# Attention A: head rows selected by zero-one products on TensorE, and two weight loads issued by ScalarE

### What is the reference?

```python
# x: (4, 512, 256); 16 heads; q and k of a head: 8 rows "sem" and 8 rows "geo" (with rope)
x = x + attn_a(layernorm(x))     # causal softmax attention, 16 heads of 16 rows, v of 16
x = x + ffn(layernorm(x))        # weights quantised to -1, 0, 1 by their mean absolute value
x = x + attn_b(layernorm(x))     # 16 heads, relu-squared attention with gates
x = x + ffn(layernorm(x))

def attn_a(x):
    q = concat([split(x @ Wq_sem.T), rope(split(x @ Wq_geo.T))], -1)
    k = concat([split(x @ Wk_sem.T), rope(split(x @ Wk_geo.T))], -1)
    scores = where(causal, (q @ k^T) / sqrt(16), -inf)
    return softmax(scores) @ v @ Wo.T
```

### What does the change do?

Zero-one matrices (`sel`) are built by GpSimd from the identity. For each group, TensorE multiplies the high and the low parts of the projections by them, so that the stacked rows of two heads of q or of one head of k appear in a PSUM bank; six banks are filled for each group, two products each. ScalarE copies five of them into `qs` and `ks`, VectorE the sixth, adding a one (`kones`) in the rows that carry the maxima. A tile of `qs` now holds two heads. `transpose_max` becomes four products of 128 columns that put the maxima into the right rows of the bank, and `max_out` copies four rows of 512 columns into `qs` without a transfer. The 24 row transfers and 8 transfers of maxima go, as do the fills of `qs` and `ks`; `parts` has three buffers and no longer lies in `U`. The two loads of the query and key weights are issued by ScalarE at its start, not by SyncE after x. The order of TensorE and of ScalarE is changed: the last projection, the values and the selections stand between the first scores, and the three sums of the feed-forward weights on ScalarE come after heads 3, 5 and 8.

The diff, cut to its core (unchanged lines are mostly left out):

```diff
@@ -34,7 +34,7 @@
-KROWS = 3 * DH
+KROWS = 6 * DH
...
@@ -116,12 +116,15 @@
-        parts = U[:, 5632:9728].rearrange("p (g a t) -> p g a t", g=NG, a=2)
-        qs = sa("qs", [P, NG, GH, S], F32R)
-        ks = sa("ks", [P, NG, GH, S], F32R)
+        qs = sa("qs", [P, PIECES, S], F32R)
+        ks = sa("ks", [P, H, S], F32R)
+        sel = sa("sel", [P, 2, 6, P], F32R)
+        sel_q, sel_k = sel[:, :, 0:2, :], sel[:, :, 2:6, :]
+        m2 = sa("m2", [P, TB, P], F32R)
+        parts = sa("parts", [P, 3, 2, S], F32R)
...
@@ -218,10 +221,12 @@
-        PJ_BANKS = ((2, 3), (4, 5), (6, 7), (0, 1))
+        PJ_BANKS = ((2, 3), (4, 5), (6, 7), (2, 3))
+        TILES = 6
+        SEL_BANKS = ((0, 1, 2, 3, 0, 1), (0, 1, 7, 0, 1, 7), (0, 1, 7, 0, 1, 7), (0, 1, 3, 0, 1, 3))
+        SEL_ON_DVE = 5
-        STACKED = 6 * 16
...
@@ -284,8 +291,6 @@
-            for k in range(KD):
-                sp.dma_start(wqk_raw[:, k * 768:(k + 1) * 768], wqk[k * P:(k + 1) * P, :]).then_inc(wqk_in[k], 16)
...
@@ -296,19 +301,9 @@
-            sp.wait_ge(ks_warm, 1)
-            sp.wait_ge(ks_ones, 1)
-            sp.wait_ge(qs_zero, 2)
-            for g in range(NG):
-                sp.wait_ge(pj_hi, g + 1)
-                for s, slot in ((0, 0), (1, 1), (0, 2), (1, 0)):
-                    stack_row(sp, g, s, slot, 0)
-                sp.wait_ge(pj_lo, g + 1)
-                for s, slot in ((0, 1), (1, 2)):
-                    stack_row(sp, g, s, slot, 1)
...
@@ -346,7 +341,7 @@
-            pool.memset(ks[:, 2:NG, :, :].bitcast(F32), 1.0).then_inc(ks_ones, 1)
+            pool.memset(sel[:, :, :, :].bitcast(F32), 0.0).then_inc(sel_zero, 1)
...
@@ -360,6 +355,25 @@
+            rows = ident.rearrange("p (s i c h) -> p s c h i", s=2, c=2, h=2)
+            def slot(left, at):
+                return left[:, :, at * 2 * DH:(at + 1) * 2 * DH]
+            pool.wait_ge(ident_in, 16)
+            pool.wait_ge(sel_zero, 1)
+            for part, at in ((0, 0), (0, 1), (1, 2)):
+                pool.tensor_scalar(slot(sel_q[:, part], at).rearrange("p c (h i) -> p c h i", h=2), rows[:, 0],
+                                   1.0, None, ALU.mult).then_inc(sel_set, 1)
+            for part, at in ((0, 0), (1, 1), (0, 2)):
+                for hh in range(2):
+                    pool.tensor_scalar(slot(sel_k[:, part].rearrange("p (c h) m -> p h c m", h=2)[:, hh], at)[:, :, hh * DH:(hh + 1) * DH],
+                                       rows[:, 1, :, hh, :], 1.0, None, ALU.mult).then_inc(sel_set, 1)
+            pool.tensor_scalar(ident_r[:, :], ident, 1.0, None, ALU.mult).then_inc(sel_set, 1)
+            pool.tensor_tensor(kones[:, :], ident[:, KROWS:KROWS + PIECE], ident[:, KROWS + PIECE:KROWS + 2 * PIECE],
+                               ALU.add).then_inc(sel_set, 1)
...
@@ -480,11 +493,9 @@
+            for k in range(KD):
+                act.dma_start(wqk_raw[:, k * 768:(k + 1) * 768], wqk[k * P:(k + 1) * P, :]).then_inc(wqk_in[k], 16)
-            act.wait_ge(warm_set, 2)
-            for i in range(2):
-                act.activation(qs[:, 2 * i:2 * i + 2].rearrange("p k h t -> p (k h t)"), zero[:, :].broadcast_to([P, 2 * GH * S]),
-                               ACT.Copy).then_inc(qs_zero, 1)
...
@@ -515,28 +526,47 @@
             act.activation(woa_hi[:, :, :].rearrange("p k c -> p (k c)"), woa_raw, ACT.Copy).then_inc(wa_hi, 1)
-            for g in range(NG):
+            def parts_high(g):
                 act.wait_ge(pj_rot, g + 1)
-                act.activation(parts[:, g, 0].bitcast(F32R), rot[:, g % 2, 1], ACT.Copy).then_inc(pj_hi, 1)
-                if g in (1, 2):
-                    sum_weights(g - 1)
+                if g == 3:
+                    act.wait_ge(sel_mm, TILES)
+                act.activation(parts[:, g % 3, 0], rot[:, g % 2, 1], ACT.Copy).then_inc(pj_hi, 1)
+            def stack(g, first, n):
+                for i in range(first, first + n):
+                    act.wait_ge(sel_mm, TILES * g + i + 1)
+                    pair, r = divmod(i, 3)
+                    src = bank[SEL_BANKS[g][i]]
+                    if r:
+                        act.activation(ks[:, GH * g + 2 * pair + r - 1, :], src, ACT.Identity, bias=kones[:, r - 1:r]).then_inc(sel_act, 1)
+                    else:
+                        act.activation(qs[:, 2 * g + pair, :], src, ACT.Copy).then_inc(sel_act, 1)
+            def max_out(q):
+                act.wait_ge(m_tr, q + 1)
+                act.wait_ge(p1_red, 3 * PIECE * (q + 1))
+                act.activation(qs[KROWS:KROWS + 2 * MROWS, q, :], bank[TR_BANK][KROWS:KROWS + 2 * MROWS, :], ACT.Copy).then_inc(m_copied, 1)
+            parts_high(0)
+            act.wait_ge(sel_set, 11)
+            parts_high(1)
+            parts_high(2)
+            stack(0, 0, 5)
+            parts_high(3)
+            stack(1, 0, 5)
+            stack(2, 0, 5)
             act.wait_ge(vg_pad, 2)
+            max_out(0)
             values_copied(0)
-            def max_out(q):
-                k, g = divmod(PIECE * q, GH)
-                act.wait_ge(m_tr, q + 1)
-                if q >= 1:
-                    act.wait_ge(m_in[q - 1], 16)
-                act.activation(mT[:, :], bank[TR_BANK][0:MROWS * PIECE * TB, 0:P], ACT.Copy).then_inc(m_copied, 1)
-                act.wait_ge(m_copied, q + 1)
-                act.wait_ge(p1_red, 3 * PIECE * (q + 1))
-                act.dma_start(qs[KROWS:KROWS + MROWS, k, g:g + PIECE, :].rearrange("p h t -> p (h t)").bitcast(F32),
-                              mT[:, :]).then_inc(m_in[q], 16)
+            stack(3, 0, 5)
...
@@ -569,12 +598,12 @@
-            max_out(0)
-            values_copied(1)
             for u in range(STEPS):
                 exps(u)
-                if u == 8:
-                    sum_weights(2)
+                if u == 0:
+                    values_copied(1)
+                if u in (3, 5, 8):
+                    sum_weights((3, 5, 8).index(u))
                 if u == 12:
...
@@ -755,7 +784,8 @@
-            dve.memset(ks[:, 0:2, :, :].bitcast(F32), 1.0).then_inc(ks_warm, 1)
+            dve.memset(qs[:, 0, :].bitcast(F32), 1.0).then_inc(warm_one, 1)
+            dve.memset(m2[:, :, :].bitcast(F32), 0.0).then_inc(m2_zero, 1)
...
@@ -768,16 +798,29 @@
-            for g in range(NG):
+            def rotate_low(g):
+                dve.wait_ge(pj_hi, g + 1)
+                dve.tensor_tensor(parts[:, g % 3, 1], rot[:, g % 2, 1], parts[:, g % 3, 0].bitcast(F32), ALU.subtract).then_inc(pj_lo, 1)
+            def rotate(g):
                 dve.tensor_tensor(rot[:, g % 2, 0], plain, trig[:, 0], ALU.mult).then_inc(pj_t, 1)
+                if g:
+                    rotate_low(g - 1)
                 dve.wait_ge(pj_mm, 2 * g + 2)
                 dve.tensor_tensor(rot[:, g % 2, 1], rot[:, g % 2, 1], rot[:, g % 2, 0], ALU.add).then_inc(pj_rot, 1)
-                dve.wait_ge(pj_hi, g + 1)
-                dve.tensor_tensor(parts[:, g, 1].bitcast(F32R), rot[:, g % 2, 1], parts[:, g, 0], ALU.subtract).then_inc(pj_lo, 1)
+            def stack_last(g):
+                if g == 0:
+                    dve.wait_ge(sel_set, 11)
+                dve.wait_ge(sel_mm, TILES * (g + 1))
+                dve.tensor_scalar(ks[:, GH * (g + 1) - 1, :], bank[SEL_BANKS[g][SEL_ON_DVE]], kones[:, 1:2], None, ALU.add).then_inc(sel_dve, 1)
...
@@ -805,13 +848,17 @@
-                n = PIECE * TB
+                rows = m2[:, :, KROWS:KROWS + 2 * MROWS].rearrange("p t (r h) -> p r h t", r=MROWS)
+                found = mx[:, :].rearrange("p (h t) -> p h t", h=PIECE)
-                dve.tensor_tensor(m2[:, 0:n], zero[:, :].broadcast_to([P, n]), mx[:, :], ALU.subtract).then_inc(m_split, 1)
+                else:
+                    dve.wait_ge(m2_zero, 1)
+                dve.tensor_tensor(rows[:, 0], zero[:, :].rearrange("p (o u) -> p o u", o=1).broadcast_to([P, PIECE, TB]),
+                                  found, ALU.subtract).then_inc(m_split, 1)
-                dve.scalar_tensor_tensor(m2[:, n:2 * n], mx[:, :], -1.0, m2[:, 0:n].bitcast(F32), ALU.mult, ALU.subtract).then_inc(m_split, 1)
+                dve.scalar_tensor_tensor(rows[:, 1], found, -1.0, rows[:, 0].bitcast(F32), ALU.mult, ALU.subtract).then_inc(m_split, 1)
...
@@ -829,11 +876,20 @@
+            rotate(0)
+            rotate(1)
+            rotate(2)
+            stack_last(0)
+            rotate(3)
+            rotate_low(3)
+            stack_last(1)
+                if n in (1, 3):
+                    stack_last((n + 3) // 2)
...
@@ -1137,6 +1193,8 @@
+                if g == 3:
+                    stacked(4, pe)
...
@@ -1155,27 +1213,53 @@
-            for g in range(NG):
-                project_parts(g)
                 if i == 0:
-                    pe.wait_ge(pj_t, 2)
+                    pe.wait_ge(pj_t, 2 * NG)
                     pe.wait_ge(wa_lo, 1)
+                else:
+                    stacked(NG * TILES, pe)
                 for t in (2 * i, 2 * i + 1):
```

(104 more changed lines are left out.)

### Where does the old version spend its time?

The page is one execution under the profiler, slowest core; times in us unless marked ns, Lnnn a source line. Parts: engine busy times, 40 slices in busy tenths (PEclk is TensorE's granted clock), DMA queues, the critical chain, the costliest instruction groups (busy, mean ns, idle before and its releaser), DMA issues.

```text
span 296.0 us, 4772 instructions; the slowest of 8 cores (292.0 to 296.0 us)
## 1 busy us (share of the span) xinstructions
PE 256.5 (87%) x1623; PEld 216.3 (73%) x1623; DVE 210.6 (71%) x504; ACT 156.1 (53%) x318; POOL 129.5 (44%) x129
## 2 busy tenths in 40 slices
PE   7895928999977996898998996998969989898895
PEld 5684716667555685697898896897958979897784
DVE  7588824787467899746969769489596795947544
ACT  9834005577732344146958376365763666846242
POOL 9640000000502068745677395584874848271400
PEclk9999577999999999897999797799987999999998
DMA  6979993000020235400004003012030000000001
GB/s 161 252 184 122 124 125 96 6 2 2 3 86 40 52 108 163 125 0 0 3 0 152 10 0 126 1 54 107 0 125 2 0 3 0 2 0 0 0 2 37
DMA packets 7767, 16.83 MB, mean 57 GB/s; under 512 B 1280, under 2 KB 3840, under 8 KB 7744
## 3 DMA queue, kind: packets, MB, share of 16 engines
q1 hardware_dynamic: 7600, 16.47, 24.3%
q10 hardware_dynamic: 144, 0.07, 0.1%
HBM read 13.06 MB, written 0.26 MB: 45 GB/s over the span
## 4 chain that ended last, share of the span: by engine, by line
PE 47%; DVE 23%; POOL 10%; issue 9%; DMA 5%; ACT 4%; DVEq 0%; POOLq 0%; ACTq 0%
PE psum L1461 10%; PE psum L1106 6%; DMA qs<-mT 5%; PE psum L1310 5%; DVE attn L930 4%; PE psum L1186 3%; PE psum L1487 3%; PE psum L1225 3%; PE psum L1206 3%; DVE kst L937 3%; PE psum L1323 2%; POOL ninv L443 2%; DVE qinv L952 2%; DVE big_lo L888 1%; DVE stats L731 1%
## 5 line engine op out<-in xcount | busy, mean ns | idle before, releaser
L801 DVE CUSTOM_DVE_ANT_0 xn<-psum,maskrow 128x512 f32<-128x512 f32 (+1 forms) x64 | 27.4, 487 | 14.4 <-PE psum L1186 13.9
L632 ACT ACTIVATE relu<-psum,bias,scale 128x256 f32<-128x256 f32 x64 | 31.8, 568 | 6.5 <-PE psum L1448 4.9
L1461 PE MATMUL psum<-attn,vsb 128*128 128x256 f32 x128 | 35.0, 423 | 0.0
L400 POOL TENSOR_TENSOR w_lo<-w_raw,w_hi 128x512 fp32r<-128x512 f32 (+1 forms) x24 | 29.2, 1229 | 11.9 <-DVE w_hi L870 11.9
L559 ACT ACTIVATE U<-psum 128x512 f32<-128x512 f32 (+1 forms) x48 | 21.9, 531 | 18.3 <-PE psum L1211 18.3
L930 DVE TENSOR_TENSOR attn<-relu 128x512 f32<-128x512 f32 x32 | 28.4, 892 | 4.6 <-ACT relu L632 4.5
L1461 PEld LDWEIGHTS psum<-attn,vsb 128*128 128x128 f32 x128 | 26.3, 215 | 3.6
L435 POOL TENSOR_TENSOR kvinv<-kvss,expo 128x8 f32<-128x8 f32 x8 | 13.1, 1636 | 30.2 <-DVE kvss L977 30.2
L380 POOL TENSOR_SCALAR thr<-total 128x3 f32<-128x3 f32 x1 | 0.2, 196 | 58.6 <-ACT total L580 58.6
L1206 PE MATMUL psum<-qs,ks 128*128 128x512 f32 (+1 forms) x64 | 17.7, 376 | 7.0 <-DMA qs<-mT 7.0
L1186 PE MATMUL psum<-ks,qs 128*128 128x512 f32 (+1 forms) x64 | 18.8, 418 | 3.8 <-DMA ks<-U 2.4
(11 more groups left out here) (207 smaller groups left out, 773.8 us busy)
## 6 DMA issues: line engine op xcount, KB each, us to landing
w_raw<-in_wb SPq DMA_DIRECT2D x8, 896.0 KB, 5.4
ffn_raw<-in_w SPq DMA_DIRECT2D x3, 768.0 KB, 8.6
qs<-U SPq DMA_DIRECT2D x12, 128.0 KB, 7.6
ks<-U SPq DMA_DIRECT2D x12, 128.0 KB, 8.2
qw_raw<-in_wq SPq DMA_DIRECT2D x4, 256.0 KB, 5.2
U<-in_wqk SPq DMA_DIRECT2D x2, 384.0 KB, 6.9
xres<-in_x SPq DMA_DIRECT2D x2, 256.0 KB, 3.6
U<-in_consts SPq DMA_DIRECT2D x2, 128.0 KB, 6.9
```

The lines of the kernel that those rows point to most:

```text
L400: pool.tensor_tensor(w_lo[p % 2][:, at], w_raw[p % 2][:, at], w_hi[p % 2][:, at].bitcast(F32), ALU.subtract).then_inc(w_lo_set, 1)
L632: act.activation(relu[hh][:, j, :], bank[SIM_BANKS[j // 2]][:, (j % 2) * OWN:(j % 2 + 1) * OWN], ACT.Relu, bias=bias[p % 2][:, j, hh:hh + ...
L801: last = dve.tensor_tensor_reduce(masked[:, (3 * n + j) % 2, c:c + w], bank[to][:, c:c + w], maskrow[:, S - w:S], 1.0, -3.0e38, ALU.add, A ...
L1461: last = pe.matmul(bank[AGG_BANKS[hh]][:, 0:OWN], vsb[p % 2][:, j, hh, :], attn[hh][:, j, :], start=(j == 0), stop=(j == TB - 1))
```

### How long did it take before?

| | |
|---|---|
| time, median of 3 runs | 296.98 us (296.96 to 297.86) |
| the profiled execution: its time, span of its slowest core (core 4) | 298.13 us, 296.0 us |
| spans of the 8 cores | 292.0 to 296.0 us |
| TensorE busy, share of the span | 256.5 us, 87% |
| VectorE busy | 210.6 us, 71% |
| ScalarE busy | 156.1 us, 53% |
| GpSimd busy | 129.5 us, 44% |
| mean granted TensorE clock, cores 0 to 7 | 0.945, 0.947, 0.947, 0.939, 0.928, 0.939, 0.945, 0.948 |

### What was expected?

Attention was taken as bound by a transfer until 45 us, then by TensorE. Loss 3.6 us against gain 1.0 + 1.9 + 0.7 = 3.6 us, plus perhaps 0.7 us gain: 296.3 us, range 291.5 to 300.5.

### Did it help?

Change in run time: +3.6%.

The changed kernel took 308.24 us (median of 8 runs, 307.14 to 308.69) against 297.56 us (8 runs) of the kernel before: ratio 1.0357, 95% interval 1.0341 to 1.0374. It is slower by 10.7 us, outside the range of the prediction, and on the other side.

What follows compares the result with a forecast made beforehand.

Steps and rivals of the forecast that it cites:

- The freed start: Kernel start: no 4,096-element memsets or fills and earlier weight loads may add another 0.7 us of gain.
- The first scores2 at about 44 us: End of the selection stage: following the new order, scores2(0) starts at about 44 us, only 1 us earlier than before.
- the fourth projection be rotated at about 30 us: Selection stage: the second group of evictions can't begin before this rotation, at about 30 us.
- The 48 selecting products cost about 12 us of TensorE: Selection stage: priced from ten projection products of 512 columns taking 2.55 us; about 12 us of TensorE.
- The stretch after the first scores2: Attention after scores2(0): clock and transfer gains of 1.9 and 0.7 us, against 3.6 us of added work.
- 3.6 us of loss: After scores2(0): project_tokens(1) no longer hidden 1.6 us, wider transposes 1.3 us, ScalarE's sums and maximum copies 0.7 us.
- 2.6 us of gain: After scores2(0): the clock staying up returns about 1.9 us, the later row-maximum transfers going returns 0.7 us.
- the transposes of the maxima: After scores2(0), on TensorE: eight transposes grow from 128 to 512 columns, 1.3 us of loss.
- The half of the values that now lies there: After scores2(0): project_tokens(1), 12 products of 256 columns, no longer hides under the wait; 1.6 us of loss.
- the clock did not stay up everywhere: After scores2(0): TensorE's clock was to stay up, returning about 1.9 us of the five at 0.62.
- ScalarE's sums: After scores2(0): two weight sums of 1.5 us, with wider maximum copies, on a 75% busy ScalarE; perhaps 0.7 us shows.
- The rival: ScalarE's evictions delay selection groups two and four, its sums the exponentials; scores2(0) at 46.5 us, about 300 us; slower overall: 0.39.

### Why was the prediction wrong?

The loss of 10.7 us has two main causes. The loads of the query and key weights, issued by ScalarE at its start, delay x: with them alone put back on SyncE the changed kernel took 303.36 us instead of 308.24 us (4.9 us less), and with them alone moved to ScalarE the kernel before went from 297.6 to 302.3 us (4.7 us more). And the order of the selection stage leaves TensorE waiting, with its clock low behind the wait: with the loads back and the fourth projection put ahead of the first group of selecting products, the time was 299.13 us (another 4.2 us less). That leaves about 1.7 us over the kernel before, which no run took out. In this part "scores2" is the second pass of the scores (less their maximum), and its first product marks the end of the selection stage.

- **"The freed start (no 4,096-element memsets or fills, earlier weight loads) may add another 0.7 us of gain." This step failed worst.** The earlier loads were forecast as a gain and cost 4.9 us. They carry 384 KB each and went out on ScalarE's queue at 0.7 us, beside x on SyncE's, and x took 6.5 and 8.8 us to land on the slowest core instead of 3.1 and 4.1 us. Everything starts with x: the first projection began at 15.3 to 17.5 us instead of 12.1 us. The weights, for their part, came long before use: ScalarE copied the first of them at 5.4 us and then waited 6.5 us for the transposes of x. Without the early loads the freed start gave little: the first projection at 10.7 to 12.0 us. The Trainium skill, "DMA: Bandwidth & Descriptors", section "Queues, rings and completion order", says that SyncE's and ScalarE's queues are rings on the same 16 DMA engines, each of which alternates between rings packet by packet. The trace agrees that they share, x taking about twice as long beside the loads; the alternation by packets no run here shows.
- **The first scores2 at about 44 us: the second step that failed.** Measured 51.8 to 54.2 us, and 48.0 to 49.1 us with the loads put back. The forecast let the fourth projection be rotated at about 30 us, because the second group of evictions waits for it; with the loads back that rotation ended at 31.3 to 32.4 us, and the first scores2 followed it by almost 17 us, not 14. The forecast names no idle time in the first selection. But ScalarE had the high part of group three ahead of its first eviction, so TensorE stood 2.2 to 2.3 us in the middle of the group, and the fourth projection came behind it at a low granted clock (in the changed kernel 0.67 from 30 to 35 us, 4.62 us for 12 products instead of about 3.1 us). With nine useless products in that idle time the kernel took 301.94 us instead of 303.36 us. With the fourth projection ahead of the selection the first scores2 began at 43.2 to 43.9 us, about where the forecast had it, but in an order that the change does not have, and partly by luck: there too almost 18 us lie between the fourth rotation (ended at 26.1 us on core 0) and the first scores2 (43.85 us). Which pieces of this way the forecast priced too low stays open, as it gives none of them.
- **"The 48 selecting products cost about 12 us of TensorE": right in size, but not what was lost.** Twelve take 2.9 to 3.3 us. Leaving out half of them gave no time back (304.79 us against 303.36 us): TensorE waited longer, at a lower clock. In the better order all 48 of them fit in front of a first scores2 that is earlier than before (43.2 to 43.9 us against 44.3 to 45.2 us).
- **The stretch after the first scores2: right way, terms too small and one missing.** The prediction had 3.6 us of loss against 2.6 us of gain here, 1.0 us net; measured, the stretch from the first scores2 to x added grew from 45.4 to 46.7 us to 48.3 to 49.7 us, about 3 us. On cores without a fall of the clock TensorE was busy for 44.4 us of it instead of 42.6 us and idle for 4.0 us instead of 2.8 us. The mis-sized term is the transposes of the maxima: four products of 128 columns take 0.45 us against 0.11 us for one, so seven in the stretch add 2.4 us, not the 1.3 us that was put down for eight; about that comes out (estimate: 1.4 us) if the added columns are priced at the rate of 512-column products. The half of the values that now lies there cost 1.50 us, as forecast (1.6 us). The missing term is a wait: ScalarE holds back the exponentials until these values are made and copied, and TensorE waits 1.4 us for it on every core. And the clock did not stay up everywhere: behind this wait it fell on two of the eight cores, the slowest one among them, whose stretch is 1.3 us longer than that of the six others. That these terms are the remaining loss is read from the trace; no run took them out.
- **ScalarE's sums: 0.7 us forecast.** Moving two of them into idle time left the kernel with the loads back at 303.39 us, against 303.36 us. They stood in the chain of waits, but TensorE was nearly as much the bound: the stretch became 0.4 us shorter.
- **The rival, "ScalarE becomes the bound ... about 300 us", was nearer, but 8 us short.** It named the evictions of the selection; it too missed x, the largest part.

### What carries over to other kernels?

A load issued early on a second queue was not free here: ask which transfer the first instruction waits for, and issue nothing large beside it. When, as here, the weights are not needed before x, their early arrival buys nothing. When a wait for data is replaced by work on an engine, follow the new order bank by bank and engine by engine; a helper engine that has one more thing to do first can open an idle stretch on TensorE, and the clock can make it dearer than its length. The same holds for a copy that stands between two steps of a pipeline and waits for late work, as that of the values did here. Put independent work (here the last projection) into such a stretch before trimming the work around it, and price short products by short products, not by columns.

### What did the runs show of the hardware?

- Taking 24 of 48 selecting products out of the kernel with the loads put back left the first scores2 where it was (48.1 to 49.6 us against 48.0 to 49.1 us), with the granted clock at 0.50 to 0.66 from 35 to 40 us, where it had been 1.00, and TensorE idle for 3.0 to 3.2 us instead of 2.2 to 2.3 us in the first group. Less work gave no less time.
- VectorE's subtraction for the low part of the weights, both inputs in SBUF, ran beside GpSimd's subtraction of the same kind in the kernel after, because GpSimd's building of the selection matrices had pushed the latter later. On core 0 VectorE's first took 2.25 us instead of 0.42 us; on core 4 each of the three took 0.85 to 0.96 us. The two timelines of the kernel after, core 0:

```profile
15.93 2.92 DVE L796 TENSOR_TENSOR big_lo<-U,big_hi 128x256 fp32r<-128x256 f32 x3
```

```profile
15.75 2.14 POOL L379 TENSOR_TENSOR big_lo<-U,big_hi 128x256 fp32r<-128x256 f32 x3
```

  Before (core 4), GpSimd's three ended at 11.66 us, VectorE's three began at 11.79 us and took 1.09 us. The Trainium skill, "SBUF — State Buffer", section "Who interferes with whom", says that a VectorE instruction with two SBUF inputs contends with a GpSimd instruction that reads SBUF, through a shared port. The trace agrees. On core 0 TensorE waited 0.57 us for it, a small part of the loss.
- At the full clock four products of 128 columns took 0.45 us (0.11 us each), twelve of 256 columns 1.48 us (0.12 us each), and a pair of 512 columns steps by 0.45 us (0.23 us each): halving 512 columns halves the time, and halving again gives nothing.
